# One read of expert 6's rows between its products, and the first x in four transfers

### What is the reference?

```python
def layernorm(x):
    return (x - mean(x)) / sqrt(var(x) + 1e-5)

# Mamba: DI = 512 channels, 16 states, 4 taps
xn = layernorm(x) * norm_w + norm_b
xi, z = split(xn @ in_proj_w.T)
xc = silu(causal_conv(xi, conv_w) + conv_b)
xp = xc @ x_proj_w.T                       # dt, B (16), C (16)
delta = softplus(xp[..., :1] * dt_w + dt_b)
h = exp(delta * A) * h + delta * B * xc    # scan over 2048 steps
y = (sum_n(h * C) + xc * D_skip) * silu(z)
x1 = layernorm(x + x + y @ out_proj_w.T)

# experts: 8, top 2 of them chosen, at most 640 tokens in each (a token without a place is dropped there)
gates = softmax(x1 @ router_w + router_b)
ffn = sum over the token's experts e:
          gates[e] * (gelu(x1 @ w1[e] + b1[e]) @ w2[e] + b2[e])
out = layernorm(x1 + ffn)
```

### Which lines change?

At the start, x of section 0 comes in four transfers, a tile each, ahead of the projection's weights, which move from ScalarE's DMA queue to SyncE's; the norm's and the convolution's weights go the other way. Each tile has its own statistics, root and normalisation, the latter on VectorE in one instruction; VectorE also writes the second half of xnT, and 14 of the 50 warming transposes are left out.

At the end, expert 6's rows are gathered before its own products, and VectorE adds the weighted product on chip (`mid_stats`); the scatter-add of them remains, for expert 7's gather, which now stands behind it. Three of the eight passes of statistics come before expert 6's first tile, then one between two tiles, and two behind the fourth tile. Expert 7's bias is put into `yg` ahead of its products, so that one instruction takes the product from PSUM.

```diff
...
@@ -499,10 +500,9 @@
                 sp.wait_ge(x1_done, QT * (r + 1))
                 sp.dma_start(y_v[r], rows[:, :, 0, 0:DIM]).then_inc(y_stored, 16)
 
-            load_x(0)
-            sp.dma_start(nw_sb[:, :], norm_w).then_inc(norm_in, 16)
-            sp.dma_start(nb_sb[:, :], norm_b).then_inc(norm_in, 16)
-            sp.dma_start(cw_sb[:, :, :], conv_w.rearrange("(g p) o j -> p g (o j)", p=P)).then_inc(conv_in, 16)
+            for i in range(QT):
+                sp.dma_start(x_in[:, i, :], x_v[0, :, i, :]).then_inc(first_x_in[i], 16)
+            sp.dma_start(in_sb[:, :, :], in_w.rearrange("(k p) n -> p k n", p=P)).then_inc(in_proj_in, 16)
             sp.dma_start(cb_sb[:, :], conv_b).then_inc(small_in, 16)
             sp.dma_start(ds_sb[:, :], d_skip).then_inc(small_in, 16)
             sp.dma_start(alog_sb[:, :, :], a_log.rearrange("(g p) n -> p g n", p=P)).then_inc(small_in, 16)
...
@@ -604,14 +604,14 @@
 
                 pool.wait_ge(mv1_done, QT * (s + 1))
                 pool.tensor_scalar(veps[:, :], mv[:, :, 1], EPS, None, ALU.add).then_inc(veps1_done, 1)
-                pool.wait_ge(veps1_done, s + 1)
+                pool.wait_ge(veps1_done, QT + s)
                 pool.tensor_tensor(rstd[:, :], veps[:, :], mhalf[:, :], ALU.pow).then_inc(rstd1_done, 1)
 
             def front_shift(s):
 
-                pool.wait_ge(rstd1_done, s + 1)
+                pool.wait_ge(rstd1_done, QT + s)
                 pool.tensor_tensor(shift[:, :], mv[:, :, 0], rstd[:, :], ALU.mult).then_inc(shift1_made, 1)
-                pool.wait_ge(shift1_made, 2 * s + 1)
+                pool.wait_ge(shift1_made, 2 * s - 1)
                 pool.tensor_scalar(shift[:, :], shift[:, :], -1.0, None, ALU.mult).then_inc(shift1_made, 1)
 
             def back_shift(b):
...
@@ -681,7 +681,6 @@
                     slot_rows[:, :], bass.IndirectOffsetOnAxis(ap=slot[:, i, k:k + 1], axis=0),
                     rows[:, i, k, :], None, bounds_check=SLOTS - 1, oob_is_err=False).then_inc(scattered, 16)
 
-            front_shift(0)
             first_rstd(1)
             front_shift(1)
             for g in range(DG - 1):
...
@@ -783,28 +782,29 @@
             pool.wait_ge(added, 16 * ST * LATE + 16)
             pool.sem_inc(landed, 1)
             pool.wait_ge(gidx_done, LATE + 1)
-            for s in range(FT + 2):
+            pool.wait_ge(mid_zeroed, 2)
+            gather(LATE, ym, mid_in)
+            for s in range(4):
                 all_rstd(s)
             for s in yt_in:
                 pool.wait_ge(s, 16)
-            add_rows(LATE, 0)
-            all_rstd(6)
-            add_rows(LATE, 1)
-            all_rstd(7)
-            for t in range(2, ST):
+            pool.wait_ge(mid_in, 16 * ST)
+            for t in range(ST):
                 add_rows(LATE, t)
-
-
-            pool.wait_ge(added, 16 * ST * (LATE + 1) + 16)
-            pool.wait_ge(mid_zeroed, 2)
-            gather(LATE, ym, mid_in)
-            pool.wait_ge(yg_zeroed, 1)
-            pool.wait_ge(gidx_done, EXPERTS)
-            gather(LATE + 1, yg, yg_in)
+                if t < 3:
+                    all_rstd(t + 4)
+                if t == 2:
+                    all_rstd(7)
+
+
             pool.wait_ge(mmv_done, ST)
             pool.tensor_scalar(mveps[:, :], mmv[:, :, 1], EPS, None, ALU.add).then_inc(mveps_done, 1)
             pool.wait_ge(mveps_done, 1)
             pool.tensor_tensor(mrstd[:, :], mveps[:, :], mhalf5[:, :], ALU.pow).then_inc(mrstd_done, 1)
+            pool.wait_ge(added, 16 * ST * (LATE + 1) + 16)
+            pool.wait_ge(yg_zeroed, 1)
+            pool.wait_ge(gidx_done, EXPERTS)
+            gather(LATE + 1, yg, yg_in)
             pool.wait_ge(out_stored, 16 * (NT // FT))
             for t in range(ST):
                 pool.wait_ge(mo_done, t + 1)
...
@@ -855,7 +855,7 @@
             def front_rstd(s):
                 act.wait_ge(mv1_done, QT * (s + 1))
                 act.activation(veps[:, :], mv[:, :, 1], ACT.Ln, bias=eps[:, 0:1]).then_inc(veps1_done, 1)
-                act.wait_ge(veps1_done, s + 1)
+                act.wait_ge(veps1_done, QT + s)
                 act.activation(rstd[:, :], veps[:, :], ACT.Exp, scale=-0.5).then_inc(rstd1_done, 1)
 
             def back_rstd(b):
...
@@ -866,7 +866,7 @@
 
             def normalise(s, i):
 
-                act.wait_ge(shift1_made, 2 * (s + 1))
+                act.wait_ge(shift1_made, 2 * s)
                 act.activation(x_in[:, i, :], x_in[:, i, :], ACT.Identity, bias=shift[:, i:i + 1],
                                scale=rstd[:, i:i + 1]).then_inc(xn_done, 1)
 
...
@@ -967,15 +967,18 @@
                 act.activation(gexp[:, :, :], gd[:, :, :], ACT.Exp).then_inc(gexp_done, 1)
 
             act.preload_act_table_set("natural_log_exp_and_others")
-            act.dma_start(in_sb[:, :, :], in_w.rearrange("(k p) n -> p k n", p=P)).then_inc(in_proj_in, 16)
+            act.dma_start(nw_sb[:, :], norm_w).then_inc(norm_in, 16)
+            act.dma_start(nb_sb[:, :], norm_b).then_inc(norm_in, 16)
+            act.dma_start(cw_sb[:, :, :], conv_w.rearrange("(g p) o j -> p g (o j)", p=P)).then_inc(conv_in, 16)
             act.wait_ge(zeros_made, 4)
             take_halo(0)
-            front_rstd(0)
             for i in range(QT):
-                normalise(0, i)
+                act.wait_ge(mv1_done, i + 1)
+                act.activation(veps[:, i:i + 1], mv[:, i, 1:2], ACT.Ln, bias=eps[:, 0:1]).then_inc(veps1_done, 1)
+                act.wait_ge(veps1_done, i + 1)
+                act.activation(rstd[:, i:i + 1], veps[:, i:i + 1], ACT.Exp, scale=-0.5).then_inc(rstd1_done, 1)
             act.wait_ge(norm_in, 32)
-            for k in range(KD):
-                take_xnT(0, k)
+            take_xnT(0, 0)
             act.preload_act_table_set("silu_and_others")
             for g in FIRST_GROUPS[:3]:
                 take_xi(0, g)
...
@@ -1298,7 +1301,7 @@
                           start=False, stop=True, skip_group_check=True).then_inc(filled, 1)
 
             pe.wait_ge(masks_made, 8)
-            keep_warm(u_ps[1], 50)
+            keep_warm(u_ps[1], 36)
             for k in range(KD):
                 x_norm_T(0, k)
             keep_warm(u_ps[1], 10)
...
@@ -1502,7 +1505,10 @@
                                        ALU.mult, ALU.add).then_inc(scans, 1)
 
             def front_stats(s, i):
-                dve.wait_ge(x_loaded, 16 * (s + 1))
+                if s:
+                    dve.wait_ge(x_loaded, 16 * s)
+                else:
+                    dve.wait_ge(first_x_in[i], 16)
                 dve.bn_stats(stat[:, i, :], x_in[:, i, :]).then_inc(st1_done, 1)
 
             def front_mean(s, i):
...
@@ -1669,16 +1675,27 @@
 
             dve.memset(empty_row[:, 0:ROW - 1], 0.0).then_inc(empty_made, 1)
             dve.memset(empty_row[:, ROW - 1:ROW], FAR).then_inc(empty_made, 1)
+            front_stats(0, 0)
+            front_mean(0, 0)
             for i in range(QT):
-                front_stats(0, i)
-            for i in range(QT):
-                front_mean(0, i)
+                if i + 1 < QT:
+                    front_stats(0, i + 1)
+                    front_mean(0, i + 1)
+                dve.wait_ge(mv1_done, i + 1)
+                dve.wait_ge(rstd1_done, i + 1)
+                dve.tensor_scalar(x_in[:, i, :], x_in[:, i, :], mv[:, i, 0:1], rstd[:, i:i + 1],
+                                  ALU.subtract, ALU.mult).then_inc(xn_done, 1)
             dve.wait_ge(masks_made, 8)
             dve.wait_ge(conv_in, 16)
             for g in range(DG):
                 for j in range(HALO):
                     dve.tensor_scalar(conv_diag[:, g, j, :], ident[:, :], cw_sb[:, g, j:j + 1], None, ALU.mult)\
                         .then_inc(consts_made, 1)
+                if g == 0:
+                    wait_filled(dve, "xnT", 0, 1)
+                    dve.wait_ge(norm_in, 32)
+                    dve.tensor_scalar(xnT[:, 1, :], bank_of("xnT", 0, 1), nw_sb[:, 1:2], nb_sb[:, 1:2],
+                                      ALU.mult, ALU.add).then_inc(emptied_by("xnT", 0, 1), 1)
             dve.wait_ge(small_in, 16 * 5)
             for g in range(DG):
                 dve.tensor_scalar(skip_diag[:, g, :], ident[:, :], ds_sb[:, g:g + 1], None, ALU.mult)\
...
@@ -1789,12 +1806,14 @@
             for stage in range(2):
                 place(LAST, stage)
 
-            def take_gathered(e):
-                if e:
+            def take_gathered(e, only=None):
+                if e and only != 1:
                     dve.wait_ge(xg_in[e % 2], 16 * ((e + 1) // 2))
                     dve.wait_ge(landed, e)
                     dve.tensor_copy(gidx[:, e % 2, :], xg[:, e % 2, :, ROW - 1]).then_inc(gidx_done, 1)
                 for kd in range(KD if e else 1):
+                    if only not in (None, kd):
+                        continue
                     dve.wait_ge(xgT_psum, KD * e + kd + 1)
```

(67 more changed lines are left out.)

### What does the profiler show before the change?

One profiled execution on the slowest core, in us unless ns is written; L12 is line 12 of the kernel. 1 busy time (PEld: TensorE's weight loads), 2 busy tenths in 40 slices (PEclk: granted clock), 3 DMA queues, 4 the chain that ended last, 5 costly groups with the idle time before them and its releaser, 6 DMA issues.

```text
span 1290.0 us, 20484 instructions
## 1 busy us (share of the span) xinstructions
PE 1170.5 (91%) x7518; PEld 1003.4 (78%) x7518; DVE 883.3 (68%) x1272; ACT 936.1 (73%) x1597; POOL 876.8 (68%) x574
## 2 busy tenths in 40 slices
PE   8988898889979889997988899788889999999995
PEld 6777797788869778976977797678778888887774
DVE  4796798879888988988898888988861111111333
ACT  5899999999899989989998988999921111111350
POOL 1497877877897799889779978998953222211265
PEclk9998999999989999999999999999999999999988
DMA  3143120131213012111211210133302432333761
GB/s 87 51 147 111 45 70 34 42 94 39 67 42 95 40 65 84 51 51 44 83 43 64 69 34 37 48 116 117 105 26 82 106 81 53 71 102 102 233 163 53
DMA packets 62561, 98.19 MB, mean 76 GB/s; under 512 B 9751, under 2 KB 47788, under 8 KB 62334
## 3 DMA queue, kind: packets, MB, share of 16 engines
q1 hardware_dynamic: 51406, 79.13, 18.9%
q0 software_dynamic: 10512, 16.44, 5.6%
q10 hardware_dynamic: 544, 1.31, 0.3%
HBM read 74.13 MB, written 28.30 MB: 79 GB/s over the span
## 4 chain that ended last, share of the span: by engine, by line
PE 56%; ACT 19%; DVE 9%; POOL 6%; issue 6%; DMA 2%; POOLq 0%; DVEq 0%; ACTq 0%; SPq 0%
PE banks L1149 11%; PE banks L1474 9%; PE banks L1486 9%; PE banks L1160 8%; DVE h L1501 7%; ACT decay L827 6%; ACT uT L844 5%; PE banks L1193 4%; PE banks L1263 3%; POOL ch L651 2%; PE banks L1207 2%; PE banks L1172 2%; PE banks L1217 2%; ACT delta L936 1%; ACT xi L941 1%
## 5 line engine op out<-in xcount | busy, mean ns | idle before, releaser
L651 POOL TENSOR_TENSOR ch<-h,c_bc 128x1024 f32<-128x1024 f32 x255 | 601.9, 2374 | 106.8 <-DVE h L1501 91.9
L1501 DVE TENSOR_TENSOR_SCAN h<-decay,carry,banks 128x512 f32<-128x512 f32 x384 | 473.9, 1264 | 71.5 <-PE banks L1149 41.3
L1149 PE MATMUL banks<-ident,uT 128*128 128x128 f32 x2048 | 326.9, 284 | 73.3 <-DVE h L1501 31.1
L827 ACT ACTIVATE decay<-delta,nega 128x512 f32<-128x512 f32 x512 | 359.4, 713 | 30.4 <-DVE h L1501 27.9
L1149 PEld LDWEIGHTS banks<-ident,uT 128*128 128x128 f32 x2048 | 245.6, 145 | 138.0 <-DVE h L1501 70.5
L1160 PE MATMUL banks<-ident,ch 128*128 128x128 f32 x2048 | 313.1, 279 | 1.7 <-POOL ch L651 1.7
L1160 PEld LDWEIGHTS banks<-ident,ch 128*128 128x128 f32 x2048 | 248.1, 145 | 2.4 <-POOL ch L651 2.4
L1122 ACT ACTIVATE hid<-banks,b_sb 128x640 f32<-128x640 f32 x64 | 50.8, 793 | 203.2 <-PE banks L1474 203.2
L1501 DVE TENSOR_TENSOR_SCAN h<-decay,banks 128x512 f32<-128x512 f32 x128 | 150.5, 1206 | 33.0 <-PE banks L1149 28.7
L741 POOL DMA_INDIRECT y_rows<-eo_w,gidx x35 | 54.4, 1553 | 173.6 <-DVE eo_w L1820 163.7
L844 ACT ACTIVATE uT<-dxT_odd,bcT 128x512 f32<-128x512 f32 x232 | 158.5, 710 | 0.0
(11 more groups left out here) (198 smaller groups left out, 1548.5 us busy)
## 6 DMA issues: line engine op xcount, KB each, us to landing
c_bc<-c_rows SPq DMA_DIRECT2D x64, 512.0 KB, 3.8
w_even<-in_w_dram SPq DMA_DIRECT2D x8, 1024.0 KB, 7.0
w_odd<-in_w_dram SPq DMA_DIRECT2D x8, 1024.0 KB, 7.3
slot_rows<-rows POOLq DMA_DIRECT2D x1, 5160.0 KB, 26.1
xg<-slot_rows SPq DMA_DIRECT2D x7, 645.0 KB, 4.2
x_in<-in_x_dram SPq DMA_DIRECT2D x8, 512.0 KB, 6.5
xb<-in_x_dram SPq DMA_DIRECT2D x8, 512.0 KB, 7.9
y_rows<-rows SPq DMA_DIRECT2D x8, 512.0 KB, 6.3
```

The source lines that it names most:

```text
L651: pool.tensor_tensor(ch[:, j % RC, :, :], h[:, k % RH:k % RH + 2, :], c_bc[:, q % RB, n % 2:n % 2 + 1, :].to_broadcast([P, 2, SEC]), ALU.m ...
L827: act.activation(decay[:, k % RD, :], delta[:, c % 2, g, :], ACT.Exp, scale=nega[:, n % NST, g:g + 1]).then_inc(decay_done, 1)
L1149: mm = pe.transpose(u_ps[k % 2][:, tcol(i)], uT[:, n % 2, i, g * P:(g + 1) * P], ident[:, :])
L1501: dve.tensor_tensor_scan(h[:, k % RH, :], decay[:, k % RD, :], u_ps[k % 2], start, ALU.mult, ALU.add).then_inc(scans, 1)
```

### What were the times without the change?

| | |
|---|---|
| time, median of 3 runs | 1290.04 us (1289.3 to 1292.7) |
| profiled execution | 1291.73 us |
| its span | 1290.0 us |
| TensorE (PE) busy | 1170.5 us, 91% |
| VectorE (DVE) busy | 883.3 us, 68% |
| ScalarE (ACT) busy | 936.1 us, 73% |
| GpSimd (POOL) busy | 876.8 us, 68% |
| mean granted TensorE clock | 0.97 |

### What did the forecast say?

The prediction took VectorE's order of work to hold up the last stage, and a chain from x's load to release the first projection. From 1290.0 it took 10.7 us at the end and 3 at the start: 1276 us, range 1270 to 1283.

### Faster or slower?

The edit saved 1.1% of the run time.

The changed kernel takes 1276.32 us, the median of four runs (1275.81 to 1276.86), beside 1289.72 for the kernel before: a ratio of 0.9886, with a 95% interval of 0.9871 to 0.9901. The profiled executions are further apart than the medians, 1276.54 and 1291.73 us, with spans of 1274.8 and 1290.0.

A forecast was written before the change was run, and what follows sets the result against it.

The forecast's parts named there:

- The passes between the tiles: Expert 6's down products: one pass between two tiles gains TensorE 7 us, less about 1.2 for ScalarE's full pass.
- The pace of expert 7's tiles: Expert 7's down tiles: TensorE alone sets the pace, ending at 1269.6; the last tile's way takes 9.7 us, giving 1279.3.
- The start: Section 0: by tile, x ahead of weights, first projection starts near 11.5 instead of 15.48; 3 us of the 4 counted.
- The deduction for section 1: VectorE's first convolution, behind section 1's statistics, gains less, so 3 us of the 4 are counted.
- The total: Whole kernel: 1290.0 - 10.7 - 3 = 1276 us, range 1270 to 1283; faster by over 0.3% at 0.95.
- The strongest way to the other side: Expert 7's later-gathered rows and the weights queued behind x each cost more than gained: about 1294 us; slower 0.02.

### Why the prediction held in its total, and which steps did not

The main cause of the gain is at the end of the kernel: VectorE's passes of statistics no longer stand ahead of the bias that frees a PSUM bank, and expert 6's rows are read once, ahead of its products. With the changes at the end alone, and the start as it was, the kernel took 1280.4 us beside 1290.2, a gain of 9.8 us where the whole change gains 13.4; the faster start gives the rest. Of the 9.9 us that the tail gained in the traces (from expert 6's first down product to the end), 5.5 were left when six passes were put back ahead of expert 6's first tile, and 3.3 when its rows were read a second time. The bias of expert 7 put into its rows beforehand was not taken alone.

- **The passes between the tiles.** It was said that TensorE waits 4.24 us for VectorE's first bias between expert 6's tiles and waits again behind the last two passes, 7 us in all, and that 1.2 of them are taken back by ScalarE's full pass. The 7 us held, as they were read from the rows, but the second wait did not: TensorE stood still for 4.24 us, and the trace shows slower products in place of the rest. Behind that pause the granted clock was 0.50 (1.2 GHz) for at least 4.7 us, and TensorE was busy for 20.06 us with tiles that took 17.30 after the change, at 1.00. Expert 6's down products took 17.3 us to expert 7's first product where they had taken 24.35. TensorE then waited 1.65 us for the first GELU, and expert 7's up products took 19.1 us in place of 17.2, so 1.9 was taken back and not 1.2. With six passes put back ahead of the first tile the wait (4.18 us) and the clock of 0.50 came back, and the tail took 4.4 us more.
- **The pace of expert 7's tiles.** It was said that TensorE alone sets it afterwards. This step failed. In the kernel after, the chain of work that ended last leaves TensorE behind expert 6's second tile and reaches the end over VectorE's and POOL's work and the landings of their rows. There the last output row was issued 4.35 us behind TensorE's end, where it was 3.42 us with the old start, whose last tile did wait for TensorE. The 0.9 us between them is POOL's: it had waited 2.14 us for expert 6's output rows to land (1.32 with the old start), and the last tiles came every 3.24 us from VectorE and POOL, not every 3.5 from TensorE. Reading expert 6's rows a second time behind the scatter-add left TensorE's arrival at expert 7's down products as it was (36.3 us for 36.4) and made the tail 6.6 us longer: POOL's chain of scatter-add, gathers and output rows goes into the end as much as TensorE does. The near tie is why the wrong step cost little: the tail gained 9.9 us where 10.7 were forecast.
- **The start.** It was said that the first projection would begin at 11.5 instead of 15.48 and that 3 of the 4 us would last. This term was too small. It began at 9.93, and 5.6 us reached the first load of the C rows, of which 5.3 reached expert 6. x was there earlier: VectorE found its second tile there at 3.64, where it had to wait for it until 6.36 with the weights put back beside x, and there the projection began at 11.64. And the clock was not counted: the first projection took 8.04 us before, at a granted clock of 0.88, and 7.17 after, at 1.00, so it ended 6.4 us earlier. The deduction for section 1 was right: its x was loaded at 9.30 instead of 13.87 and its statistics began at 13.62 instead of 17.85, only 4.2 us earlier, and ScalarE waited 2.17 us for section 1's shift ahead of the last xi. Of the 6.4 us 5.6 were left; the 0.8 is about what was allowed for, from a base that was 2.4 larger.
- **What carried the start's gain.** With the weights put back beside x, 4.5 of the 5.6 us remained; with x in one transfer but ahead of the weights, 5.2. That does not make x's earlier landing cheap, as either measure brings most of it: one transfer was there by 4.90 ahead of the weights and by 7.65 beside them. With both put back about 2.4 us would be left, by an estimate from the trace with one transfer (2.75 us later throughout). So about 3.2 us come with x landing earlier, and about 2.4 lie in the rest: the statistics, roots and normalisations tile by tile, VectorE's one instruction in place of POOL's two shifts and ScalarE's four, half of xnT on VectorE, and fewer warming transposes. No run had both put back, and the rest was not taken apart.
- **The total.** 1276 was forecast and 1276.3 measured, and so close a hit is luck. The sum started from 1290.0, the span of the profiled execution of before, as if it were a time. That execution took 1291.73 us, 1.7 more than its span, and was itself 2.0 above the median of 1289.72; the two cancel. Start and tail gained 15.2 us in the profiles, 1.5 more than the 13.7 forecast (2.3 more at the start, 0.8 less in the tail); the medians differ by 13.4.

The strongest way to the other side, that the later read of expert 7's rows and the queued weights hold TensorE, did not come. Expert 7's rows were there at 1248.08, before its first tile ended at about 1250.6 (a fifth of 17.43 us behind 1247.10), and TensorE waited 0.27 us for the weights of the first projection.

The Trainium skill, in "DMA: Bandwidth & Descriptors", section "Anatomy of one DMA — SWDGE (gpsimd) path", splits a transfer into a fixed part of about 2 us and one that grows with its bytes. This case's traces agree in kind, though on the queues of SyncE: the four transfers of 128 KB took a median of 2.5 us from issue to landing, and the single one of 512 KB let VectorE start 4.1 us after its issue. Cutting the transfer helped the first tile more than what comes behind all four: VectorE began 1.8 us earlier (3.08 instead of 4.90), the projection 1.0 us and the C rows 0.4.

### What carries over to other kernels?

Where two PSUM banks alternate, place VectorE's side work in pieces shorter than one tile's products, between the instructions that free the banks: here one pass of about 1.9 us per 3.5 us tile removed 4.2 us of waiting and the 2.8 us that the products behind it lost at a lower granted clock. When you price a wait, look at the granted clock behind it as well. After such a repair, lay out the second chain to the end (here POOL's scatter-add, gathers and output rows) and compare it with the first, because only the later one is paid. Judge a part of a kernel by the length of its own stretch in the trace when the common stretch between scatters by more than the effect.

### What did the runs show that was not expected?

- The same code between start and tail took 948.0 to 951.4 us over the seven traces, from the first load of C rows to expert 0's first product. Such a spread is larger than what either experiment on the start did to the C rows (1.1 and 0.4 us), which is why the whole times of these two do not tell them apart.
- The 36 warming transposes, the same in code and start, took 5.55 to 6.63 us in five traces, though the granted clock reads 1.00 in 2.30:7.50 in all of them. They took 5.59 us in the kernel after, with 34 TensorE instructions in 2.30:7.50, and 6.63 us in the kernel with the second read, with 24. The projection started 0.9 us later there for it (10.85), the first load of C rows 0.2 us later. The Trainium skill, in "TensorE: Matmul & The Clock Gate", Part 1 on the clock gate, says that the number of slow products at a kernel's start varies from run to run; these counts agree, but no row here shows the clock as their cause.
- From the issue of expert 6's last output row to that of expert 7's first, which waits for the landing, it was 3.2 to 3.3 us in three traces (the kernel before, the changed end with the old start, the second read) and 3.7 to 4.2 in three others (the kernel after, the weights beside x, x in one transfer); what decides it was not found.
